# The second weight table of each expert tile copied by DMA instead of VectorE, in a routed mixture-of-experts kernel

## The chip, the core and the metric

The kernel runs on one core of one Trainium2 chip. The metric is the device time of one execution in microseconds, taken as the median of several executions; the profile is of one execution. The engines that matter here are TensorE (PE, its weight loads PEld), VectorE (DVE), ScalarE (ACT), GpSimd (POOL) and SyncE (SP), which here only issues DMAs.

## The reference

One layer on 32 x 256 tokens of 128 numbers. An adaptive layer norm, a linear attention with a running memory and a gated residual come first. The second half, where the change lies, is a mixture of eight experts, two per token:

```python
gate_probs = softmax(h @ Wg + bg)
topk_probs, topk_idx = top_k(gate_probs, 2)          # then normalised to sum 1
hid = gelu(einsum('bsd,edf->bsef', h, W1) + b1)      # D=128, F=512, E=8
y   = einsum('bsef,efd->bsed', hid, W2) + b2
x   = x + gb * einsum('bsed,bse->bsd', y, weights)   # weights: one-hot of the top two
```

The kernel computes each token's two experts only. All is in 32-bit floats; matrix products are split into a high and a low part (h and l), so that a product of two operands takes three matmuls: high by high, high by low, low by high.

## The kernel before

**Three stages.** Up to about 190 us the kernel runs the norm, the attention and the gating over 16 groups of tokens. For each group GpSimd scatters every token's row twice, with its destination, to the DRAM buffer `routed`, sorted by expert (line 414, 128 indirect DMAs of 128 rows). The split weight tables are made in this stage: `W1hl` and `W2hl` hold all eight experts' high and low parts in SBUF; the semaphore `split_lo` counts the parts that are ready. A small table (`tile_row`, `tile_exp`) then says for each of 71 tiles of 256 rows where it starts and which expert it belongs to. GpSimd still has scatters of line 414 to do when the second stage begins.

**The tile loop** (about 195 to 445 us) runs over `NTILE` = 71 tiles, unrolled, with a fixed order written out by hand on every engine. In its iteration n an engine works on tiles n, n-1, n-2 and n-3 at once:

- SyncE loads tile n from `routed` into `tin`, a ring of `SLOTS` = 8 places (`load_tile`, line 368, 132 KB). It waits first for `tile_out` of tile n-8, whose place it takes and whose destinations GpSimd reads from there. In tiles 8 to 15 it issues a write of padding rows (`put_pads`, line 292, 132 KB) ahead of each load. The row number is read from `tile_row` into a register first.
- TensorE transposes tile n (line 1201), multiplies tile n-1 by the W1 table in `W1s` (lines 1213 to 1215, 12 matmuls), tile n-2 by the W2 table in `W2s` (line 1226 with `gh`, 8 matmuls; line 1230 with `gl`, 4) and transposes the result of tile n-3 back (line 1239). The product of tile n-2 is "y"; its end is counted in `y_ps`.
- ScalarE takes the Gelu of tile n-1 from PSUM into `g` (line 594, four), casts it to the high part `gh` (line 599), then adds b2 to y of tile n-2 (line 605) and copies the result of tile n-3 to `ysb` (line 612).
- VectorE casts expert tables into the working buffers: `W2s` of tile n-1 (line 958, 128 x 1024, two buffers), subtracts `gl = g - gh` for tile n-2 (line 965), casts `th` of tile n (line 972), copies `W1s` of tile n (line 975), subtracts `tl` (line 979) and copies the biases `bs` (line 982). The expert's number is read from `tile_exp` into a register once per tile (line 973). The W2s cast waits until y of the tile two before is done, as it takes that buffer.
- GpSimd scatters each tile's 256 result rows to the DRAM buffer `y_rows` with two indirect DMAs (line 423), after `y_ready` from ScalarE. Their completion counts `tile_out`. These come behind all of line 414 in GpSimd's order.

**The tail** (from 454 us) reads `y_rows` back in 16 pieces of 512 KB into a ring of `YB` = 8 buffers `yb` laid over dead tensors (line 385); ScalarE (line 623) and VectorE (lines 996, 1001) weight the two experts' rows, GpSimd adds them to X (line 432) and SyncE stores the result (line 382). Load n+8 waits for `y_weighted` of piece n, and stores stand between the loads in SyncE's order.

Of the kernel before, what the change touches and what calls it, by code (L numbers as in the profile page):

```python
# [38 lines left out]
SLOTS = 8  # L39
YSLOTS = 4  # L40
NH = NCH // BC
YB = 8
WB = 4
# [51 lines left out]
def settle(engine):  # L95

    engine.nop(nofuse=True)
# [20 lines left out]
def build(nc, x, Wq, Wk, Wv, Wo, gate, M0, Wg, bg, W1, b1, W2, b2, c, wmod,  # L118
          c_square, c_small, c_dest, out, routed, y_rows):
    with ExitStack() as ctx:  # L120
# [32 lines left out]
        pairw = sb("pairw", [P, 2, NCH])  # L153
        stage = sb("stage", [P, 2, HALF])

# [38 lines left out]
        W1s = sb("W1s", [P, 2, 2, DFF], F32R)  # L194
        W2s = sb("W2s", [P, 2, FB, 2 * D], F32R)
        bs = sb("bs", [P, 4, FB + 1])
        th = sb("th", [P, 2, TR], F32R)
        tl = sb("tl", [P, 2, TR], F32R)
        g = stage[:, 0].rearrange("p (b f) -> p b f", b=2)

        def scratch(i, n):
            return stage[:, 1, i * 2 * P:i * 2 * P + n]

        whole_i = scratch(0, NSEG).bitcast(I32).rearrange("p (g e) -> p g e", e=NE)
        whole = scratch(1, NSEG + NE).rearrange("p (g e) -> p g e", e=NE)
        upto, first_row, jump = scratch(2, NSEG), scratch(3, NSEG + 1), scratch(4, NSEG)
        beyond = stage[:, 1, 5 * 2 * P:5 * 2 * P + 2 * NSEG].rearrange("p (i k) -> p i k", i=2)
        seg_i = scratch(7, 2).bitcast(I32)
# [5 lines left out]
        rows_flat = rows[:].rearrange("p r k c w -> p (r k c w)")  # L214
        yb = [part.rearrange("p (k c d) -> p k c d", k=2, c=BC) for half in (0, 1) for part in (
            rows_flat[:, 2 * half * 2 * BC * D:(2 * half + 1) * 2 * BC * D],
            rows_flat[:, (2 * half + 1) * 2 * BC * D:(2 * half + 2) * 2 * BC * D],
            stage[:, half, 0:2 * BC * D], stage[:, half, 2 * BC * D:4 * BC * D])]
        upd = [vS[:].rearrange("p b c d -> p b (c d)")[:, i].rearrange("p (c d) -> p c d", c=BC) for i in range(2)]
# [4 lines left out]
            "shift_ready", "ones_set", "cleared", "setup_done", "split_hi", "split_lo", "zeroed",  # L224
            "b_ps", "w1_copied", "w2_copied", "yT_ready", "yt_ps",
            "ln_var", "ln_log", "ln_sd", "ln_ready", "z1", "z2", "h_ready", "hT_ps", "hT_ready", "qk_ps", "v_ps",
# [75 lines left out]
        def _(sp):  # L302
# [50 lines left out]
            def load_tile(j):  # L353
# [14 lines left out]
                sp.dma_start(tin[:, j.place], tile_rows(row)).then_inc(tile_in[j.place], 16)  # L368
            straight(NTILE, SLOTS, load_tile)

# [262 lines left out]
        def _(dve):  # L633
# [316 lines left out]

            expert = {}

            def tile(n):
                j = n.back(1)
                b = j.place % 2
                if j.exists(NTILE):
                    at_least(dve, S["y_ps"], j.n - 1)
                    dve.tensor_copy(W2s[:, b], W2hl[:, bass.ds(expert.pop(j.n) * FB, FB), :]).then_inc(  # L958
                        S["w2_copied"], 1)
                j = n.back(2)  # L960
# [7 lines left out]
                if j.exists(NTILE):  # L968

                    dve.wait_ge(S["th_ps"], j.n + 1)  # L970
                    at_least(dve, S["mm1"], FB * (j.n - 1))
                    dve.tensor_copy(th[:, b, :], bank[b][:, 0:TR]).then_inc(S["th_ready"], 1)  # L972
                    e = dve.value_load(tile_exp[0:1, j.n:j.n + 1], min_val=0, max_val=NE - 1)
                    expert[j.n] = e
                    dve.tensor_copy(W1s[:, b].rearrange("p h f -> p (h f)"),  # L975
                                    W1hl[:, bass.ds(e, 1)].rearrange("p a h f -> p (a h f)")).then_inc(
                                        S["w1_copied"], 1)
                    dve.wait_ge(S["th_ready"], j.n * 2 + 1)
                    dve.tensor_tensor(tl[:, b, :], bank[b][:, 0:TR], th[:, b, :].bitcast(F32),
                                      ALU.subtract).then_inc(S["th_ready"], 1)  # L980
                    at_least(dve, S["yT_ready"], j.n - 3)
                    dve.tensor_copy(bs[:, j.place % 4, :],  # L982
                                    bT[:, bass.ds(e, 1), :].rearrange("p a f -> p (a f)")).then_inc(
                                        S["w1_copied"], 1)
# [19 lines left out]
        def _(pe):  # L1004
# [190 lines left out]
            def tile(n):  # L1195
# [22 lines left out]
                if j.exists(NTILE):  # L1218

                    y = bank[6 + b][:, 0:TR]  # L1220
                    pe.wait_ge(S["w2_copied"], j.n + 1)
                    pe.wait_ge(S["gh_ready"], j.n + 1)
                    at_least(pe, S["y_ready"], j.n - 1)
                    for f in range(FB):
                        for i in range(2):
                            pe.matmul(y, W2s[:, b, f, i * D:(i + 1) * D], gh[:, b, f * TR:(f + 1) * TR],  # L1226
                                      start=(f == 0 and i == 0), stop=False)
                    pe.wait_ge(S["gl_ready"], j.n + 1)
                    for f in range(FB):
                        ins = pe.matmul(y, W2s[:, b, f, 0:D], gl[:, b, f * TR:(f + 1) * TR],  # L1230
                                        start=False, stop=(f == FB - 1))
                    ins.then_inc(S["y_ps"], 1)
# [30 lines left out]
```

## Time and profile before

| | us |
|---|---|
| median of 3 runs | 494.84 |
| lowest, highest | 493.59, 496.06 |
| time of the profiled execution | 495.96 |
| its span, first to last instruction | 494.1 |
| VectorE busy | 415.3 (84%) |
| TensorE busy | 410.1 (83%) |
| ScalarE busy | 398.8 (81%) |
| GpSimd busy | 308.4 (62%) |

Busy shares are means over all three stages. To see what a tile costs, the reader looks at a stretch of the loop alone, in the views of windows, timeline and chain of waits. TensorE's granted clock is given as a share of 2.4 GHz: 1.00 or 0.50 (1.2 GHz). A timeline row gives start and duration of a record; neighbouring records of one engine overlap by some 0.1 us, as its instructions are pipelined. For SyncE a duration of several us with x2 spans two issues and the time between them.

### The profile page before, as it was taken

How to read it: one execution, taken by the hardware profiler on the slowest of the kernel's cores; microseconds unless marked ns; L12 is line 12 of the kernel's file. 1: busy time of each engine (PE TensorE's matmuls, PEld its weight loads, DVE VectorE, ACT ScalarE, POOL GpSimd, SP SyncE). 2: the span in 40 equal slices, each digit the busy share in tenths (PEclk: the TensorE clock that was granted, in tenths of full speed). 3: DMA queues.
4: the chain of work that ended last, by engine and by line, in shares of the span. 5: the costliest groups of instructions: out<-in, count | busy, mean ns of one | idle time of the engine just before them, and what ended most of it. 6: DMA issues, size and time to landing. Idle time of an engine off the chain costs nothing.

```text
span 494.1 us, 11331 instructions
## 1 busy us (share of the span) xinstructions
PE 410.1 (83%) x3136; PEld 363.2 (74%) x3136; DVE 415.3 (84%) x1347; ACT 398.8 (81%) x959; POOL 308.4 (62%) x295
## 2 busy tenths in 40 slices
PE   6989999999999742895999999999999999991000
PEld 2656776877777631895999999999999999980000
DVE  3779999999998745793999999999999999970794
ACT  3578999999998631694999999999999999990851
POOL 0002777777777777887655655655566557885474
PEclk8899999999999955797999999999999999996555
DMA  4995111111111113414433233322222332201998
GB/s 126 272 234 136 50 57 46 55 52 52 51 51 50 54 52 88 111 40 113 127 89 85 76 82 88 81 79 83 80 80 82 89 82 72 66 15 44 403 345 237
DMA packets 56172, 50.34 MB, mean 102 GB/s; under 512 B 8441, under 2 KB 45733, under 8 KB 56112
## 3 DMA queue, kind: packets, MB, share of 16 engines
q1 hardware_dynamic: 46704, 32.22, 23.7%
q0 software_dynamic: 8640, 17.06, 10.3%
q8 instruction: 25, 0.41, 0.4%
q10 hardware_dynamic: 768, 0.36, 0.3%
q14 instruction: 35, 0.29, 0.2%
HBM read 27.16 MB, written 23.37 MB: 102 GB/s over the span
## 4 chain that ended last, share of the span: by engine, by line
PE 57%; ACT 16%; DVE 9%; issue 9%; DMA 4%; POOL 1%; SPq 1%; POOLq 0%; DVEq 0%; ACTq 0%
PE bank L1226 9%; ACT stage L594 8%; PE bank L1230 4%; PE kv L1087 4%; PE bank L1071 3%; PE bank L1111 3%; PE bank L1131 3%; PE bank L1122 2%; PE kv L1213 2%; PE bank L1213 2%; PE bank L1215 2%; ACT att L605 2%; DVE bank L996 2%; PE kv L1215 2%; PE bank L1214 2%
## 5 line engine op out<-in xcount | busy, mean ns | idle before, releaser
L423 POOL DMA_INDIRECT y_rows<-hn,arena x142 | 150.3, 1059 | 82.2 <-ACT hn L612 56.9
L414 POOL DMA_INDIRECT routed<-rows,pos x128 | 136.6, 1067 | 81.9 <-DVE pos L780 43.2
L965 DVE TENSOR_TENSOR gl<-stage,gh 128x1024 fp32r<-128x1024 f32 x71 | 86.5, 1219 | 4.3 <-ACT gh L599 4.3
L1226 PE MATMUL bank<-gh,W2s 128*128 128x256 f32 x568 | 80.6, 284 | 1.2 <-ACT hn L612 1.2
L599 ACT ACTIVATE gh<-stage 128x1024 fp32r<-128x1024 f32 x71 | 75.4, 1062 | 2.3
L1226 PEld LDWEIGHTS bank<-gh,W2s 128*128 128x128 f32 x568 | 73.9, 190 | 1.5 <-issue 1.4
L594 ACT ACTIVATE stage<-kv,bs 128x256 f32<-128x256 f32 x144 | 56.7, 476 | 9.4 <-PE kv L1215 9.1
L958 DVE CAST W2s<-W2hl 128x1024 fp32r x71 | 49.3, 694 | 13.2 <-PE bank L1230 4.4
L594 ACT ACTIVATE stage<-bank,bs 128x256 f32<-128x256 f32 x140 | 55.2, 476 | 5.7 <-PE bank L1215 5.3
L975 DVE CAST W1s<-W1hl 128x1024 fp32r x71 | 48.6, 684 | 0.9 <-issue 0.9
L1230 PE MATMUL bank<-gl,W2s 128*128 128x256 f32 x284 | 45.9, 284 | 0.0
L1213 PE MATMUL kv<-th,W1s 128*128 128x256 f32 x144 | 44.3, 308 | 1.4 <-DVE bs L982 1.4
L1213 PE MATMUL bank<-th,W1s 128*128 128x256 f32 x140 | 43.4, 310 | 0.0
L1215 PE MATMUL kv<-th,W1s 128*128 128x256 f32 x144 | 41.1, 286 | 0.0
L1214 PE MATMUL kv<-tl,W1s 128*128 128x256 f32 x144 | 40.9, 284 | 0.0
L1215 PE MATMUL bank<-th,W1s 128*128 128x256 f32 x140 | 40.2, 287 | 0.0
L1214 PE MATMUL bank<-tl,W1s 128*128 128x256 f32 x140 | 39.9, 285 | 0.0
L1230 PEld LDWEIGHTS bank<-gl,W2s 128*128 128x128 f32 x284 | 39.3, 190 | 0.2 <-DVE gl L965 0.2
L1201 PE MATMUL bank<-square,arena 128*128 128x128 f32 x142 | 28.2, 282 | 9.8 <-DMA arena<-routed 9.8
L972 DVE CAST th<-bank 128x256 fp32r<-128x256 f32 x71 | 29.7, 418 | 7.5 <-PE bank L1201 7.5
L605 ACT ACTIVATE att<-bank,bs 128x256 f32<-128x256 f32 x71 | 32.5, 457 | 2.4 <-PE bank L1230 2.4
L457 ACT ACTIVATE rows<-X,rs 128x128 f32<-128x128 f32 x64 | 26.3, 482 | 8.9 <-DVE rs L703 8.9
(187 smaller groups left out, 1028.0 us busy)
## 6 DMA issues: line engine op xcount, KB each, us to landing
arena<-routed SPq DMA_DIRECT2D x71, 132.0 KB, 2.3
X<-in_L_attn_x SPq DMA_DIRECT2D x64, 64.0 KB, 2.3
rows<-y_rows SPq DMA_DIRECT2D x8, 512.0 KB, 7.2
stage<-y_rows SPq DMA_DIRECT2D x8, 512.0 KB, 6.7
out<-X SPq DMA_DIRECT2D x12, 256.0 KB, 6.2
y_rows<-hn,arena POOLq DMA_INDIRECT x142
W1hl<-in_L_ffn_W SPq DMA_DIRECT2D x2, 1024.0 KB, 6.6
routed<-rows,pos POOLq DMA_INDIRECT x128, 2.3
```

What stands on the lines that cost most here:

```text
L414: pool.indirect_dma_start(routed, bass.IndirectOffsetOnAxis(pos[:, n % RB, k * BC + j:k * BC + j + 1], 0), rows[:, n % RB, k, j, :], None) ...
L423: pool.indirect_dma_start(y_rows, bass.IndirectOffsetOnAxis(tin[:, j.place, h, D:D + 1].bitcast(I32), 0), ysb[:, j.place % YSLOTS, h, :], ...
L594: act.activation(g[:, b, f * TR:(f + 1) * TR], bank[2 + 2 * b + f // 2][:, f % 2 * TR:(f % 2 + 1) * TR], ACT.Gelu, bias=bs[:, j.place % 4, ...
L599: act.activation(gh[:, b, :], g[:, b, :], ACT.Copy).then_inc(S["gh_ready"], 1)
L958: dve.tensor_copy(W2s[:, b], W2hl[:, bass.ds(expert.pop(j.n) * FB, FB), :]).then_inc(S["w2_copied"], 1)
L965: dve.tensor_tensor(gl[:, b, :], g[:, b, :], gh[:, b, :].bitcast(F32), ALU.subtract).then_inc(S["gl_ready"], 1)
L975: dve.tensor_copy(W1s[:, b].rearrange("p h f -> p (h f)"), W1hl[:, bass.ds(e, 1)].rearrange("p a h f -> p (a h f)")).then_inc(S["w1_copied ...
L1213: pe.matmul(hid, w1h, th[:, b, :], start=True, stop=False)
L1214: pe.matmul(hid, w1h, tl[:, b, :], start=False, stop=False)
L1215: pe.matmul(hid, w1l, th[:, b, :], start=False, stop=True).then_inc(S["mm1"], 1)
L1226: pe.matmul(y, W2s[:, b, f, i * D:(i + 1) * D], gh[:, b, f * TR:(f + 1) * TR], start=(f == 0 and i == 0), stop=False)
L1230: ins = pe.matmul(y, W2s[:, b, f, 0:D], gl[:, b, f * TR:(f + 1) * TR], start=False, stop=(f == FB - 1))
```

## The change

The copy of the second table `W2s` moves from VectorE to SyncE's DMA queue: `copy_w2(j)` reads the expert's number from `tile_exp` into a register of SyncE and issues one DMA of 128 partitions x 4 KB (512 KB) from `W2hl` to `W2s`, both in SBUF. `W2s` has three buffers instead of two, each with a semaphore of its own (`w2_copied0` to `w2_copied2`). In SyncE's order the copy for tile n-3 stands right ahead of the load of tile n; it waits for `y_ps` of tile n-6, which used the buffer. SyncE also waits for `split_lo` ahead of the first load. To make room for the third buffer, `stage` (which holds `g` and small scratch tables) becomes 1024 words per partition shorter, and the tail's ring `YB` goes from 8 buffers to 7. The first table `W1s` stays with VectorE.

```diff
-YB = 8
+W2RING = 3
+W2LAG = 3
+YB = 7
...
-        stage = sb("stage", [P, 2, HALF])
+        stage = sb("stage", [P, HALF + 2 * BC * D])
...
-        W2s = sb("W2s", [P, 2, FB, 2 * D], F32R)
+        W2s = sb("W2s", [P, W2RING, FB, 2 * D], F32R)
...
-            straight(NTILE, SLOTS, load_tile)
+            def copy_w2(j):
+                b = j.n % W2RING
+                at_least(sp, S["y_ps"], j.n - W2RING + 1)
+                settle(sp)
+                e = sp.value_load(tile_exp[0:1, j.n:j.n + 1], min_val=0, max_val=NE - 1)
+                sp.dma_start(W2s[:, b].bitcast(F32).rearrange("p f d -> p (f d)"), W2hl[:, bass.ds(e * FB, FB), :].bitcast(F32).rearrange(
+                    "p f d -> p (f d)")).then_inc(S[f"w2_copied{b}"], 16)
+
+            def feed(n):
+                j = n.back(W2LAG)
+                if j.exists(NTILE):
+                    copy_w2(j)
+                if n.exists(NTILE):
+                    load_tile(n)
+            sp.wait_ge(S["split_lo"], 2 * NE)
+            straight(NTILE + W2LAG, SLOTS, feed)
...
             def tile(n):
-                j = n.back(1)
-                b = j.place % 2
-                if j.exists(NTILE):
-                    at_least(dve, S["y_ps"], j.n - 1)
-                    dve.tensor_copy(W2s[:, b], W2hl[:, bass.ds(expert.pop(j.n) * FB, FB), :]).then_inc(
-                        S["w2_copied"], 1)
...
-                    pe.wait_ge(S["w2_copied"], j.n + 1)
+                    pe.wait_ge(S[f"w2_copied{j.n % W2RING}"], 16 * (j.n // W2RING + 1))
+                    w2 = W2s[:, j.n % W2RING]
...
-                            pe.matmul(y, W2s[:, b, f, i * D:(i + 1) * D], gh[:, b, f * TR:(f + 1) * TR],
+                            pe.matmul(y, w2[:, f, i * D:(i + 1) * D], gh[:, b, f * TR:(f + 1) * TR],
```

SyncE, from the load of tile 8 to the padding write ahead of the load of tile 9 (`padpos` holds the row of the padding):

```order
@@ -65,4 +89,8 @@
 L368 ISA
 L368 DMA arena<-routed 128x2x132
+L375 TENSOR_LOAD tile_exp [waits y_ps]
+L375 ISA x2
+L376 ISA
+L376 DMA W2s<-W2hl 128x1024
 L291 TENSOR_LOAD padpos [waits rows_out0,pads_ready]
 L291 ISA x2
```

The copy of tile 6 stands between that load and the padding write, so from tile 8 to 15 SyncE issues three DMAs per tile instead of two, and one behind the other.

VectorE, one tile in the middle of the loop, from the copy of the first table to the next tile's `th`. Before:

```order
L975 COPY W1s<-W1hl 128x1024
L979 TENSOR_TENSOR tl<-bank,th 128x256 [waits th_ready]
L982 ISA [waits yT_ready]
L982 COPY bs<-bT 128x5
L958 ISA [waits y_ps]
L958 COPY W2s<-W2hl 128x1024
L965 TENSOR_TENSOR gl<-stage,gh 128x1024 [waits y_ps,gh_ready]
L972 CAST th<-bank 128x256 [waits mm1,th_ps]
```

After, the same place:

```order
L983 COPY W1s<-W1hl 128x1024
L987 TENSOR_TENSOR tl<-bank,th 128x256 [waits th_ready]
L990 ISA [waits yT_ready]
L990 COPY bs<-bT 128x5
L974 TENSOR_TENSOR gl<-stage,gh 128x1024 [waits y_ps,gh_ready]
L981 CAST th<-bank 128x256 [waits mm1,th_ps]
```

The subtraction `gl` now follows the bias copy directly; nothing else changes place on VectorE.

## Rows read from the trace of the kernel before

**Rows 1.** The page's part 1: busy us, share of the span, instructions.
```profile
PE 410.1 (83%) x3136; PEld 363.2 (74%) x3136; DVE 415.3 (84%) x1347; ACT 398.8 (81%) x959; POOL 308.4 (62%) x295
```

**Rows 2.** Chain of waits, 300 to 320 us: shares by line.
```profile
by line: PE bank L1226 28.8%; PE bank L1230 14.3%; PE bank L1215 7.3%; PE bank L1213 7.3%; PE kv L1213 7.2%; PE kv L1215 7.2%; PE kv L1214 7.2%; PE bank L1214 7.1%; PE bank L1239 7.1%; PE bank L1201 7.1%
```

**Rows 3.** Windows: us; busy (count) PE, PEld, DVE, ACT, POOL; clock; DMA share; GB/s.
```profile
310.00:348.00 38.00, 38.00 (x323) 38.00 (x322) 36.44 (x68) 37.51 (x82) 22.34 (x23) 1.00 0.30 83
```

**Rows 4.** Timeline, one tile: start, us, engine, line, operation, count, idle before.
```profile
319.27 1.07 ACT L599 ACTIVATE gh<-stage 128x1024 fp32r<-128x1024 f32 x1
319.75 0.98 POOL L423 DMA_INDIRECT y_rows<-hn,arena  x1 [0.30 <-issue]
...
319.88 0.69 DVE L958 CAST W2s<-W2hl 128x1024 fp32r x1
...
320.49 1.22 DVE L965 TENSOR_TENSOR gl<-stage,gh 128x1024 fp32r<-128x1024 f32 x1
...
321.44 1.12 PE L1226 MATMUL bank<-gh,W2s 128*128 128x256 f32 x8
...
321.78 0.99 POOL L423 DMA_INDIRECT y_rows<-hn,arena  x1 [1.05 <-ACT hn L612]
321.96 0.69 DVE L975 CAST W1s<-W1hl 128x1024 fp32r x1
...
322.58 1.06 ACT L599 ACTIVATE gh<-stage 128x1024 fp32r<-128x1024 f32 x1
...
322.80 3.74 SPq L368 DMA_DIRECT2D arena<-routed  x2
```

**Rows 5.** Timeline, the hole before tile 8.
```profile
222.56 0.98 POOL L423 DMA_INDIRECT y_rows<-hn,arena  x1 [0.30 <-issue]
...
225.58 0.38 SPq L368 DMA_DIRECT2D arena<-routed  x1
...
226.80 0.40 SPq L292 DMA_DIRECT2D routed<-padrow  x1
...
227.86 0.69 PE L1201 MATMUL bank<-square,arena 128*128 128x128 f32 x2 [5.12 <-DMA arena<-routed]
```

**Rows 6.** Timeline, second and third tile, ScalarE, VectorE and GpSimd.
```profile
204.97 1.06 ACT L599 ACTIVATE gh<-stage 128x1024 fp32r<-128x1024 f32 x1
...
206.00 0.69 DVE L958 CAST W2s<-W2hl 128x1024 fp32r x1
206.10 1.41 POOL L414 DMA_INDIRECT routed<-rows,pos  x1 [0.30 <-issue]
...
206.60 1.22 DVE L965 TENSOR_TENSOR gl<-stage,gh 128x1024 fp32r<-128x1024 f32 x1
...
210.05 1.22 DVE L965 TENSOR_TENSOR gl<-stage,gh 128x1024 fp32r<-128x1024 f32 x1
...
210.56 1.76 POOL L414 DMA_INDIRECT routed<-rows,pos  x1 [0.30 <-ACT hn L612]
...
211.52 0.68 DVE L975 CAST W1s<-W1hl 128x1024 fp32r x1
```

**Rows 7.** Windows, the tail's loads.
```profile
461.00:465.00 4.00, 0.00 (x0) 0.00 (x0) 3.93 (x12) 3.79 (x13) 2.52 (x2) 0.50 1.05 406
```

**Rows 8.** Landing times of line 385 (512 KB loads of the tail).
```profile
DMA to landing us min/median/max: 4.2/6.8/9.3
```

**Rows 9.** Chain of waits, in order of time: start, us, what.
```profile
235.46 0.96 PE bank L1226 x8
```

**Rows 10.** Timeline of the tail, group 13.
```profile
479.45 1.24 ACT L623 ACTIVATE bank<-rows,pairw 128x128 f32<-128x128 f32 x4 [2.47 <-DMA rows<-y_rows]
...
482.61 1.12 DVE L996 SCALAR_TENSOR_TENSOR bank<-rows,pairw,bank 128x128 f32<-128x128 f32 x4
```

**Rows 11.** Windows, while TensorE has nothing to do, and after.
```profile
226.00:227.00 1.00, 0.00 (x0) 0.00 (x0) 0.00 (x0) 0.00 (x0) 0.70 (x2) 0.75 0.40 73
229.00:230.00 1.00, 1.00 (x6) 1.00 (x6) 0.68 (x3) 0.07 (x1) 0.70 (x2) 0.50 0.18 66
```

More of the change, by code:

```diff
@@ L198, in build @@
         tl = sb("tl", [P, 2, TR], F32R)
-        g = stage[:, 0].rearrange("p (b f) -> p b f", b=2)
+        g = stage[:, 0:HALF].rearrange("p (b f) -> p b f", b=2)
         def scratch(i, n):
-            return stage[:, 1, i * 2 * P:i * 2 * P + n]
+            return stage[:, HALF + i * (NSEG + NE):HALF + i * (NSEG + NE) + n]
         whole_i = scratch(0, NSEG).bitcast(I32).rearrange("p (g e) -> p g e", e=NE)
@@ L206, in build @@
         upto, first_row, jump = scratch(2, NSEG), scratch(3, NSEG + 1), scratch(4, NSEG)
-        beyond = stage[:, 1, 5 * 2 * P:5 * 2 * P + 2 * NSEG].rearrange("p (i k) -> p i k", i=2)
+        beyond = scratch(5, 2 * NSEG).rearrange("p (i k) -> p i k", i=2)
         seg_i = scratch(7, 2).bitcast(I32)
@@ L214, in build @@
         rows_flat = rows[:].rearrange("p r k c w -> p (r k c w)")
[L215 to L218, printed above, removed]
+        yb = [part[:, i * 2 * BC * D:(i + 1) * 2 * BC * D].rearrange("p (k c d) -> p k c d", k=2, c=BC)
+              for part, count in ((rows_flat, 4), (stage, 3)) for i in range(count)]
         upd = [vS[:].rearrange("p b c d -> p b (c d)")[:, i].rearrange("p (c d) -> p c d", c=BC) for i in range(2)]
@@ L224, in build @@
             "shift_ready", "ones_set", "cleared", "setup_done", "split_hi", "split_lo", "zeroed",
-            "b_ps", "w1_copied", "w2_copied", "yT_ready", "yt_ps",
+            "b_ps", "w1_copied", "w2_copied0", "w2_copied1", "w2_copied2", "yT_ready", "yt_ps",
             "ln_var", "ln_log", "ln_sd", "ln_ready", "z1", "z2", "h_ready", "hT_ps", "hT_ready", "qk_ps", "v_ps",
@@ L949, in _ @@
             dve.tensor_tensor(pairw[:, 1, :], pairw[:, 1, :], pairw[:, 0, :], ALU.mult).then_inc(S["w_ready"], 1)
-            expert = {}
             def tile(n):
-                j = n.back(1)
-                b = j.place % 2
-                if j.exists(NTILE):
-                    at_least(dve, S["y_ps"], j.n - 1)
-                    dve.tensor_copy(W2s[:, b], W2hl[:, bass.ds(expert.pop(j.n) * FB, FB), :]).then_inc(
-                        S["w2_copied"], 1)
                 j = n.back(2)
@@ L973, in tile @@
                     e = dve.value_load(tile_exp[0:1, j.n:j.n + 1], min_val=0, max_val=NE - 1)
-                    expert[j.n] = e
                     dve.tensor_copy(W1s[:, b].rearrange("p h f -> p (h f)"),
@@ L1229, in tile @@
                     for f in range(FB):
-                        ins = pe.matmul(y, W2s[:, b, f, 0:D], gl[:, b, f * TR:(f + 1) * TR],
+                        ins = pe.matmul(y, w2[:, f, 0:D], gl[:, b, f * TR:(f + 1) * TR],
                                         start=False, stop=(f == FB - 1))
```

## The prediction

> **What bounds the kernel now.** The page's busy times come first, and they mislead: VectorE 84%, TensorE 83%, ScalarE 81% [rows 1]. VectorE leads, and the change takes work from it, so the question is who paces the loop over the 71 expert tiles, which fills 195 to 445 us. The chain of waits between 300 and 320 us is all TensorE: every line in it is one of its matmuls or transposes [rows 2]. The windows view agrees: TensorE is busy 38.00 of 38.00 us at full clock (1.00, 2.4 GHz), VectorE 36.44 [rows 3]. One tile takes 3.31 us, from one split of ScalarE (gh, line 599) to the next, 322.58 - 319.27 [rows 4]. ScalarE, at 37.51 of 38 us, is as full. So TensorE and ScalarE each fill the 3.31 us, and a lighter VectorE shortens no tile.
>
> What can move is the edges: the one big hole in the loop, SyncE's queue, and the tail. The hole: TensorE has nothing to do until 227.86, when tile 8 is transposed; its load was issued at 225.58, because its slot of tin is free only once GpSimd has scattered the outputs of tile 0, whose second half GpSimd began at 222.56 [rows 5]. GpSimd is late since it is still scattering routed rows.
>
> **Part 1: 71 casts of W2s leave VectorE.** Each is 0.69 us [rows 4], 49 us in all. Worth on the path: zero in the steady loop. The subtraction gl then starts when gh is ready instead of behind the cast: gh ends at 319.27 + 1.07 = 320.34, gl starts at 320.49 now, about 320.38 then, 0.11 us earlier. gl's reader on TensorE does not wait for it, so that brings nothing by itself; what is next is TensorE.
>
> But GpSimd's scatters depend on where VectorE's instructions lie. A free one takes 0.97 to 0.99 us [rows 4]. The one at 206.10 took 1.41: it began inside the W2s cast (206.00 to 206.69) and ended 0.82 after it, although gl ran from 206.60. The one at 210.56 took 1.76: it began inside gl (210.05 to 211.27) and ended at 212.32, 0.12 after the cast of W1s, 211.52 to 212.20 [rows 6]. So I read two points: 0.12 us after its start a scatter is held by a running cast or gl until that ends; 0.72 later it is held by a running cast, not by gl; it ends 0.12 after that. The next starts 0.30 later. The Trainium skill, "SBUF — State Buffer", section "SBUF: two separate sides", says that a two-port VectorE copy locks GpSimd out of descriptor writing, and two SBUF inputs lock out only its reads of SBUF; the rows fit both halves. Read alone, that rule promises that GpSimd gains from the change; this is rival 1.
>
> Now with the new times. gh of tile 1 ends at 204.97 + 1.06 = 206.03, so gl starts at 206.07, not 206.60. GpSimd's scatter at about 206.1 reaches its first point at 206.23, inside gl: held until 207.29, and then at 208.01 by the cast of W1s (it starts 1.47 after gl, as 321.96 - 320.49 in [rows 4]: 207.54 to 208.22), end 208.34, not 207.51. From there two scatters per tile run in step with VectorE, one of them held as at 210.56. Stepped through to the stall, with 0.97 for free ones, the scatters of tile 0 end at 225.2, not 222.56 + 0.98 = 223.54: **+1.7 us**. Bounds: one place gained in that step instead of lost, half a tile, -1.7; as much again lost, +3.3. I take +1.7, as the model gives the end of both held scatters in [rows 6] within 0.02 us.
>
> In the steady loop GpSimd starts at 321.78, its first point is 321.90; the W1s cast moves from 321.96 to 321.85 and may now hold it. Then its second scatter ends up to 1.9 us later. It has room: tile loads go out 7 tiles ahead of use. Cost zero, but it shortens the time left for the copies (part 2).
>
> **Part 2: 71 copies of 512 KB on SyncE's queue.** No row shows a copy inside SBUF. Its landing: floor from a tile load of 132 KB, 227.86 - 225.58 = 2.3 us [rows 5], plus the other 380 KB at 406 GB/s [rows 7], 0.9: 3.2. Top from the 512 KB loads of the tail: 4.2 the quickest, 6.8 the median, these in a full queue [rows 8]. The DMA engines are 0.30 busy in the steady loop [rows 3], more in the first tiles; I take 4.5. (The Trainium skill, "DMA: Bandwidth & Descriptors", "Where 436 GB/s comes from": the fabric's 435 GB/s binds inside SBUF; 1.2 us for 512 KB, by that a landing of 3.2 after the same start, no cost at all below; no run here shows it yet.)
>
> Steady loop: copy j is queued behind the load of tile j + 2. That load goes out at 322.80, 2.07 after the scatter that ended at 320.73 [rows 4], the copy 1.2 later at 324.0, and with GpSimd 1.9 late at 325.9. The y that starts at 321.44 is that of tile j-3 [rows 4], so y(j) starts at 321.44 + 3 x 3.31 = 331.4. So 5.5 to 7.4 us are there for 4.5: **0**. SyncE issues two DMAs per tile, 2 x 1.2 = 2.4 of 3.31 us: it keeps up.
>
> Except in tiles 8 to 15, where it also issues a padding write each. Load to padding takes 226.80 - 225.58 = 1.22 us [rows 5]; three of them are 3.6 us per tile against 3.31. Copy(6) is one behind load(8); copy(13) is 22 steps behind it: 26.4 us. TensorE starts y(7) at 235.46 [rows 9], 9.9 after load(8), so y(13) at 9.9 + 6 x 3.31 = 29.7. Left for the landing: 3.3 us, needed 4.5: **+1.2 us** (0 at 3.2, +3.5 at 6.8). It is not made up, as TensorE has no slack. At the start, copies 0 to 2 go out from about 196.5 us, one load between each two; y(0) follows the two first tiles' W1 matmuls, some 7 us later: covered, though the DMA engines are busier there.
>
> **Part 3: ring of 7 in the tail, wait for split_lo.** The wait for split_lo is met long before the first load. Load n+7 in place of n+8 goes out one group later. The latest now is group 13: ScalarE takes it up at 479.45, as it lands, and is done 1.24 later; VectorE comes to it at 482.61 [rows 10], 1.9 us to spare. Then group 12 has that place in the queue and is needed one group, nearly 1.8 us, earlier. About **+0.2**, at most +2, if each later one loses that much. The stores are the same bytes through a full queue.
>
> Sum: 0 + 1.7 + 1.2 + 0.2 = +3.1 us. Against the profiled execution (span 494.1, time 495.96) that is 499.1; that execution is 1.1 above the median of 494.84, so **497.9** for the median.
>
> **Rivals.** 1. GpSimd gains. For it: each held scatter that a W2s cast held (206.10) is freed, and the skill's rule. Against: gl moves into the freed place. If it gains half a tile: -1.7 + 1.2 + 0.2, 494.5. If TensorE then resumes at 226.2, it is before the clock falls: the granted clock is 0.75 in 226 to 227, with TensorE at 0.00 us busy, and 0.50 (1.2 GHz) in 229 to 230 [rows 11]. The stretch from 227.86 to 235.46 is 7.6 us; at full clock 4 transposes and yt (0.66), 24 matmuls of W1s (2.88) and 12 of W2s (1.44) take 5.0. Then a further -2.6: 491.9, faster.
> 2. The copies starve TensorE through the loop: decides from a landing of 5.5 us (7.4 where GpSimd isn't late). Each us above costs a sixth per tile, as the load ahead of the copy waits for a tile six before it: landing 6.8, some 55 tiles x 1.3/6 = +12, or less as GpSimd recovers; with part 1 about 505. For it: the queue is shared with tile loads. Against: the share of 0.30. Slower.
> 3. VectorE paced the tile after all. Then the tile falls to what ScalarE needs, by [rows 3] 3.31 x 37.51/38 = 3.27 us at best: 71 x 0.04 = -3.0, with the three losses 494.9. Against it: TensorE's 38.00 of 38.00.
> 4. The change does not do what it says: a copy lands right after its wait and VectorE still carries its cast; excluded, the order shows the cast gone.
>
> **How the numbers follow.** What a measurement of this kernel can tell from no change is about 0.5%, 2.5 us: 492.4 to 497.3. The forecast case (both losses at the start, 496 to 501) 0.50, of which 0.32 lie above 497.3. Start neutral or better by half a tile, clock as before (494 to 496.5): 0.25. Clock kept, rival 1 in full: 0.08. Rival 2: 0.14. Rival 3 alone: 0.03. Faster 0.08, same 0.18 + 0.25 + 0.03 = 0.46, slower 0.32 + 0.14 = 0.46. The range leaves out rival 1 in full and the upper part of rival 2: 493.6 to 502.5.
>
> **What would show it.** Tile period 3.31, TensorE busy throughout. The scatter at 206.1 longer than 1.41, tile 8's load near 227.3. Copies landing in 4 to 5 us. TensorE waiting for W2s in tiles 11 to 13 and nowhere else. GpSimd without its 1.05 us pauses in the loop. Wrong if the load of tile 8 goes out before 225.6, if a wait for a copy returns every tile, or if tiles get shorter.

## The result, and the profile after

| | before | after |
|---|---|---|
| median, us | 495.45 | 500.31 |
| lowest, highest | 493.42, 496.75 | 499.00, 502.87 |
| runs | 6 | 6 |
| profiled execution: time, span | 495.96, 494.1 | 499.00, 497.0 |

The changed kernel is slower: ratio 1.011 (95% interval 1.008 to 1.014), +4.9 us. The forecast of 497.9 lay 2.4 us below it; the range, up to 502.5, holds it. (0.6 of the 2.4 come from the kernel before, 495.45 here against 494.84 in the runs of the forecast.) The profiled execution after was the quickest of its six, so its +2.9 us of span understates the median.

VectorE has its 71 casts less, and the page shows it at once: 373.7 us in 1276 instructions, where [rows 1] had 415.3 us in 1347. (That is 41.6 us and not 71 x 0.69 = 49, since each cast's record overlapped its neighbour's by about 0.1 us, and busy time counts the overlap once.) Part 1 of the page after:

```profile
PE 410.0 (82%) x3136; PEld 361.6 (73%) x3136; DVE 373.7 (75%) x1276; ACT 398.5 (80%) x959; POOL 308.8 (62%) x295
```

To see where the time went, the span is cut at three events found in both traces: the load of tile 0, the transposes of tile 8 (the end of the hole), the first load of the tail.

| stretch, us | before | after | difference |
|---|---|---|---|
| start to load of tile 0 | 193.03 | 190.68 | -2.35 |
| load of tile 0 to transposes of tile 8 | 34.83 | 34.43 | -0.40 |
| transposes of tile 8 to first load of the tail | 226.17 | 230.65 | +4.48 |
| first load of the tail to the end | 40.07 | 41.24 | +1.17 |

The first row varies by itself: over the kernels below it lies between 190.7 and 193.0, though only two of them add anything to that stage (the matmuls of the clock experiments). Without it the sum is +5.25, near the +4.9 of the medians. So the loss is in the loop, after tile 8. The windows view says in which part of it; its columns are those of [rows 3]. Before:

```profile
234.00:242.00 8.00, 8.00 (x70) 8.00 (x69) 7.74 (x14) 7.44 (x18) 5.10 (x5) 1.00 0.45 123
...
262.00:400.00 138.00, 138.00 (x1167) 137.78 (x1167) 131.71 (x252) 135.95 (x292) 83.05 (x84) 1.00 0.30 82
```

After:

```profile
234.00:242.00 8.00, 6.99 (x55) 6.31 (x54) 5.23 (x10) 6.59 (x16) 6.55 (x5) 1.00 0.75 228
242.00:250.00 8.00, 7.19 (x56) 6.65 (x56) 5.50 (x10) 6.38 (x15) 4.09 (x5) 1.00 0.69 232
250.00:258.00 8.00, 6.78 (x51) 6.14 (x52) 5.51 (x10) 6.17 (x15) 4.47 (x5) 1.00 0.71 235
262.00:400.00 138.00, 138.00 (x1169) 138.00 (x1168) 107.08 (x207) 135.93 (x293) 80.77 (x84) 1.00 0.71 241
```

From 262 to 400 us both kernels keep TensorE busy without a gap, with the DMA share up from 0.30 to 0.71 and VectorE down by 24.6 us: no tile got shorter, none longer. Between 234 and 258 us TensorE lost 1.01 + 0.81 + 1.22 = 3.0 us; before it was busy throughout there. Idle time counts only what lies beyond the last record's end, so it understates the loss. By count TensorE ran 55 + 56 + 51 = 162 matmuls in these 24 us, against 70 in each 8 us before, 48 fewer; at 8 us for 70 that is 5.5 us. What it waited for stands in its rows of the timeline, after:

```profile
235.86 1.22 PE L1235 MATMUL bank<-gh,W2s 128*128 128x256 f32 x8 [0.34 <-DMA W2s<-W2hl]
...
238.16 0.44 PE L1209 MATMUL bank<-square,arena 128*128 128x128 f32 x2 [0.37 <-DMA arena<-routed]
...
242.78 0.44 PE L1209 MATMUL bank<-square,arena 128*128 128x128 f32 x2 [1.07 <-DMA arena<-routed]
...
250.28 0.44 PE L1209 MATMUL bank<-square,arena 128*128 128x128 f32 x2 [0.31 <-DMA arena<-routed]
...
254.65 0.44 PE L1209 MATMUL bank<-square,arena 128*128 128x128 f32 x2 [0.50 <-DMA arena<-routed]
...
256.88 1.22 PE L1235 MATMUL bank<-gh,W2s 128*128 128x256 f32 x8 [0.35 <-DMA W2s<-W2hl]
```

Four of the six waits are for a tile load (`arena<-routed`), not for a weight copy, and they make 2.25 of the 2.94 us. (They are those of tiles 11, 12, 14 and 15; the two for a copy are those of tiles 8 and 13.) Both are issued by SyncE, in tiles 8 to 15 with a padding write between them. SyncE's timeline after, from the load of tile 8 to that of tile 11:

```profile
222.85 0.39 SPq L368 DMA_DIRECT2D arena<-routed  x1
224.03 0.52 SPq L376 DMA_DIRECT2D W2s<-W2hl  x1
225.37 0.40 SPq L292 DMA_DIRECT2D routed<-padrow  x1
227.30 0.38 SPq L368 DMA_DIRECT2D arena<-routed  x1
228.47 0.50 SPq L376 DMA_DIRECT2D W2s<-W2hl  x1
229.79 0.41 SPq L292 DMA_DIRECT2D routed<-padrow  x1
231.38 0.39 SPq L368 DMA_DIRECT2D arena<-routed  x1
...
235.51 0.38 SPq L368 DMA_DIRECT2D arena<-routed  x1
```

From load to load it takes 231.38 - 227.30 = 4.1 us, and again 235.51 - 231.38 = 4.1 (4.45 for the first pair, 4.18 on average up to the load of tile 15), while a tile takes 3.31. Its steps are 1.2 (load to copy), 1.3 (copy to padding) and 1.6 (padding to load). In the whole of 222 to 262 us SyncE waited for a semaphore once, ahead of the load of tile 8; after that it issues without a pause and falls behind. The chain of waits says the same: SyncE's own instructions carry it, up to the DMA that TensorE waits for. Chain after, pieces between 246 and 258 us:

```profile
246.84 0.71 SPq L367
...
249.17 0.50 SPq L376
...
251.04 0.59 SPq L367
...
253.58 3.25 DMA W2s<-W2hl
256.88 1.22 PE bank L1235 x8
```

L367 is the load of the tile's row number into a register, which takes 0.71 and 0.59 us in these pieces; the last copy lands 3.25 us after its issue.

How late each tile becomes can be read off TensorE's transposes in the timeline: start of those of tile 8 + k, less the start of those of tile 8, less k x 3.31 us.

| k | 1 | 3 | 5 | 7 | 9 | 12 | 30 |
|---|---|---|---|---|---|---|---|
| before | 2.46 | 2.47 | 2.48 | 2.49 | 2.50 | 2.51 | 2.55 |
| after | 1.74 | 3.12 | 4.64 | 6.37 | 7.21 | 7.22 | 7.27 |

Before, nothing is lost after the first step (that step is at half clock). After, 5.5 us are lost between tile 9 and tile 17, about 0.7 a tile, the same 5.5 as by the count of matmuls, and nothing from then on. The loads up to that of tile 15 stand behind a padding write, the later ones do not.

### The profile page after: what moved, and what is told of

The parts are those of the page before. It is cut to its first block, busy times and chain, and to the rows that moved or that the text cites. A ratio compares the mean times of both kernels' runs of the same rounds, so it can differ in the third digit from the quotient of the medians.

```text
span 497.0 us, 11612 instructions
## 1 busy us (share of the span) xinstructions
PE 410.0 (82%) x3136; PEld 361.6 (73%) x3136; DVE 373.7 (75%) x1276; ACT 398.5 (80%) x959; POOL 308.8 (62%) x295
## 4 chain that ended last, share of the span: by engine, by line
POOL 29%; issue 27%; ACT 22%; DVE 8%; PE 4%; DMA 4%; SPq 4%; POOLq 1%; ACTq 0%; DVEq 0%
POOL routed L431 25%; ACT stage L611 14%; ACT att L622 4%; POOL y_rows L440 4%; DVE bank L1004 3%; ACT hn L629 2%; DVE vS L1009 1%; DMA arena<-routed 1%; SPq L367 1%; DMA y_rows<-hn,arena 1%; DMA rows<-y_rows 1%; DMA X<-in_L_attn_x 1%; DMA W2s<-W2hl 1%; DVE Mst L728 1%; SPq L368 0%
## 5 line engine op out<-in xcount | busy, mean ns | idle before, releaser
L431 POOL DMA_INDIRECT routed<-rows,pos x128 | 135.8, 1061 | 79.9 <-DVE pos L797 41.2
L1223 PE MATMUL kv<-th,W1s 128*128 128x256 f32 x144 | 41.2, 286 | 0.0
L1095 PE MATMUL kv<-wqkv,arena 128*128 128x160 f32 x128 | 30.6, 336 | 0.0
```

Source lines behind the costliest of these rows:

```text
L431: pool.indirect_dma_start(routed, bass.IndirectOffsetOnAxis(pos[:, n % RB, k * BC + j:k * BC + j + 1], 0), rows[:, n % RB, k, j, :], None) ...
L1223: pe.matmul(hid, w1l, th[:, b, :], start=False, stop=True).then_inc(S["mm1"], 1)
```

## Experiments

The theory after the result: **SyncE's time per tile, in the eight tiles with padding writes, is the new bound.** The rivals: the bytes of the copies (their landing), the missing VectorE casts (GpSimd's phase and the length of the hole), the ring of 7 in the tail, and TensorE's clock after the hole. Intervals are 95%, each kernel against runs of the kernel before on the same chip.

**The casts without their successor.** The kernel before, with the W2s casts left out after the first two tiles and no copy in their place, so that later tiles are multiplied by those two tables (lines shortened here; TensorE's wait for a cast is capped at two likewise).

```diff
-                    at_least(dve, S["y_ps"], j.n - 1)
-                    dve.tensor_copy(W2s[:, b], W2hl[...]).then_inc(S["w2_copied"], 1)
+                    if j.n < 2:
+                        dve.tensor_copy(W2s[:, b], W2hl[...]).then_inc(S["w2_copied"], 1)
```

> The kernel before with the casts of W2s left out but for the first two tiles; all later tiles are multiplied by those two tables, so that part of the computation is left out. No DMA in its place. It shows what VectorE's relief is worth alone. Theory (TensorE and ScalarE pace the tile): period 3.31 as before, whole within 2 us of before; what moves is the hole before tile 8, by the phase of GpSimd's scatters, up to 1.7 us either way. Rival (VectorE paced): period 3.27, 3 us faster.

Measured: 495.27 us, ratio 1.0006 (0.998 to 1.003). Its window:

```profile
262.00:400.00 138.00, 138.00 (x1169) 138.00 (x1168) 106.91 (x210) 136.00 (x293) 112.70 (x84) 1.00 0.30 82
```

Taking the casts away with nothing in their place gains nothing that the interval (1 us either way, roughly) can show, and no tile is shorter. So the price of the change is that of its other parts. A second thing is seen here: GpSimd's 84 scatters take 112.7 us where they took 83.05 before, 1.34 us each instead of 0.99. In this execution they were held all through the loop, and TensorE's 138.00 us show that nobody waited for them.

**A quarter of each copy.** The changed kernel, each copy from the fourth on moves 128 of its 512 KB. What is left out is three quarters of each table; SyncE's order and count of instructions stay.

```diff
+                part = FB if j.n < W2RING else 1
-                sp.dma_start(W2s[:, b]..., W2hl[:, bass.ds(e * FB, FB), :]...)
+                sp.dma_start(W2s[:, b, 0:part]..., W2hl[:, bass.ds(e * FB, part), :]...)
```

> The changed kernel, but each copy from tile 3 on moves only the first 128 of the 512 KB; the rest of the table stays as it was, so that part of the data is left out. Same count of DMAs on SyncE. Theory (SyncE's time per instruction sets its 4.1 us per tile): pitch of the loads of tiles 9 to 15 stays at 4.0 to 4.2 us, whole within 1 us of the changed kernel. Rival (the bytes in flight hold SyncE back or delay what it waits for): pitch falls to 3.6 us or less, whole 2 to 4 us faster than the changed kernel.

Measured: 496.97 us, 1.0050 (1.0027 to 1.0073). The theory's expectation was missed: the whole is 3.4 us below the changed kernel, not within 1, and the pitch (load to load) is 3.8 us, between the 4.0 of the theory and the 3.6 of the rival. Three quarters of the bytes gone take away two thirds of the loss, so the bytes count. But no weight copy is waited for any more, and TensorE still waits for tile loads. Waits of TensorE, 222 to 262 us, in this kernel (us in total, times, longest; the 5.1 is the hole):

```profile
PE bank L1210 <- DMA arena<-routed: 6.2, 3, 5.1
```

And SyncE's own pace has changed. Its timeline in this kernel:

```profile
227.97 0.38 SPq L368 DMA_DIRECT2D arena<-routed  x1
229.14 0.50 SPq L377 DMA_DIRECT2D W2s<-W2hl  x1
230.47 0.41 SPq L292 DMA_DIRECT2D routed<-padrow  x1
231.76 0.39 SPq L368 DMA_DIRECT2D arena<-routed  x1
```

Load to load is 3.8 us instead of 4.1; the step from padding to load is 1.29 instead of 1.6. The bytes act, in good part, through SyncE's register loads, of the row number (L367) and of the expert (L375). Groups of instructions at these lines (duration in ns, min/median/max), with whole copies:

```profile
L367 SPq TENSOR_LOAD <-tile_row x71: 262/274/865, 189.7 to 432.5; - x71
L375 SPq TENSOR_LOAD <-tile_exp x71: 263/522/827, 193.6 to 437.7; - x71
```

with quarter copies:

```profile
L367 SPq TENSOR_LOAD <-tile_row x71: 262/269/492, 190.5 to 430.6; - x71
L375 SPq TENSOR_LOAD <-tile_exp x71: 262/269/600, 194.6 to 435.9; - x71
```

In the tiles with padding writes it is the one of L367 that is slow: behind the padding write it takes 0.56 to 0.71 us in the chain of the changed kernel and 0.27 (once 0.36) here. In the steady loop it is that of L375, whose median falls from 0.52 to 0.27 us. The issue of the copy itself takes 0.50 us with 512 KB and with 128.

**The padding writes spread.** The changed kernel with the eight padding writes ahead of the loads of tiles 16, 20, ... 44, instead of 8, 9, ... 15.

```diff
-                if SLOTS <= j.n < SLOTS + NE:
-                    put_pads(sp, (j.n - SLOTS,))
+                if j.n % 4 == 0 and 2 * SLOTS <= j.n < 2 * SLOTS + 4 * NE:
+                    put_pads(sp, ((j.n - 2 * SLOTS) // 4,))
```

> The changed kernel with one edit: the eight padding writes of SyncE stand ahead of the loads of tiles 16, 20, ..., 44 instead of 8 to 15. Theory (SyncE's queue, three DMAs per tile of 4.1 us against a tile of 3.31, costs the 4.5 us between tile 8 and the tail): the stretch from tile 8's transposes to the first load of the tail falls from 230.6 to 226 to 227 us, the whole about 4 us below the changed kernel, within 1.5 us of the kernel before. Rival (the 512 KB copies themselves slow the other transfers, wherever the padding stands): the stretch stays at 229 to 231, gain under 1.5 us.

Measured: 496.63 us, 1.0028 (1.0003 to 1.0053). Not one byte less is moved and not one instruction less issued, and +4.9 us become +1.1. The stretch from tile 8 to the tail falls to 228.16 us, less far than the 226 to 227 expected.

**Both at once**, spread writes and quarter copies:

> The changed kernel with the padding writes spread and each copy from tile 3 on cut to 128 of 512 KB (the rest of the table stays as it was: part of the data is left out). The fourth corner to changed, quarter and spread. Theory (a queue that falls behind by the pitch times eight tiles less a slack of some 2 us): with spread padding nothing is behind, so the bytes matter little: stretch from tile 8 to the tail 226 to 227 us, whole 0.2 to 0.5 us above the kernel before, from the ring of 7. Rival (bytes cost by themselves, 3.3 us, wherever the padding is): 493 to 494.

Measured: 494.57 us, 0.9986 (0.9969 to 1.0003). The stretch is 225.01 us. Both are below what the theory expected (226 to 227 us, 0.2 to 0.5 us above the kernel before): fewer bytes help even where the padding writes are spread.

**The spread alone, in the kernel before** (the same edit there):

> The kernel before with its padding writes spread likewise, no copies by DMA. Theory: its queue has room (loads wait for GpSimd), so the time stays within 0.5 us of the kernel before. Rival (the padding burst costs the kernel before as well): 1 us or more faster.

Measured: 495.37 us, 1.0001 (0.998 to 1.002). Moving the padding writes is no gain in itself, as expected.

**The changed kernel once more**, unedited, beside these two:

> The changed kernel once more, unedited, beside the next two on one chip. Theory: 1.0 to 1.1% above the kernel before, pitch of the loads of tiles 9 to 15 at 4.1 us, stretch from tile 8 to the tail 230 to 231 us.

Measured: 500.34 us, 1.010 (1.008 to 1.012), stretch 231.02 us, as in the first runs. So the four medians over the kernel before of their own job:

| | copies of 512 KB | copies of 128 KB |
|---|---|---|
| padding writes in tiles 8 to 15 | +4.9 | +1.5 |
| padding writes spread | +1.1 | -0.9 (not clear of 0) |

The two edits do not add: spreading takes away 3.8, the quarter copies 3.4, both 5.8. They act on one queue, by fewer instructions in a row or by quicker ones. But each still brings something beside the other: 2.4 us the spreading with short copies, 2.0 the short copies with spread writes (0.6 to 3.6 by the intervals). So about 2 us of the bytes' price are not the crowding of tiles 8 to 15. The lateness by tiles, read as above, one profiled execution of each:

| k | 1 | 3 | 5 | 7 | 9 | 12 | 30 |
|---|---|---|---|---|---|---|---|
| changed, again | 1.56 | 2.91 | 4.87 | 6.35 | 7.53 | 7.55 | 7.60 |
| quarter copies | 2.43 | 2.44 | 3.91 | 4.15 | 4.39 | 4.39 | 4.45 |
| spread | 1.45 | 1.47 | 2.17 | 2.18 | 3.65 | 3.66 | 4.79 |
| both | 1.56 | 1.56 | 1.57 | 1.58 | 1.59 | 1.60 | 1.64 |
| before, spread | 1.76 | 1.87 | 1.87 | 1.88 | 1.89 | 1.89 | 1.93 |

With whole copies and spread writes three steps are left, each with one wait of TensorE: 0.42 us for a tile load at k = 4, 1.08 for a copy at k = 9, 0.81 for a copy between k = 12 and 30. In the chain of that at k = 9:

```profile
252.30 4.60 DMA W2s<-W2hl
...
256.95 1.22 PE bank L1235 x8
```

That copy landed in 4.6 us, and the one at 282.82 us in 4.96, against the 3.25 of the changed kernel's chain. It is not the padding write that makes them slow. Read from the semaphores' updates in the traces, the copies of the changed kernel that stand between the loads and the padding writes of tiles 8 to 15 landed in 2.9 to 3.25 us; over all its 71 the median is 3.2 and the slowest 5.15, in the steady loop, where there are no padding writes. In the spread kernel it is 3.3, and up to 5.1. A landing that is now and then 1.5 to 2 us longer is therefore the second price of the copies, paid wherever SyncE is not far enough ahead; why some are longer was not found.

**The ring of the tail.** The kernel before with `YB = 7` and the shorter `stage`, nothing else of the change:

> The kernel before with the tail part of the change alone: ring of 7 buffers instead of 8 and the shorter stage. Theory (the tail's extra 1.2 us in the changed profile come from the ring): tail from the first load to the end 41.2 us instead of 40.1, the whole +1.2 us. Rival (the tail's length varies by that much from run to run): 40.1, the whole within 0.3 us.

Measured: 495.83 us, 1.0003 (0.9986 to 1.002). And the changed kernel with spread writes and an eighth buffer again, laid over the first half of `gh`, which is dead by then:

```diff
-YB = 7
+YB = 8
...
+        yb.append(gh[:, 0, :].bitcast(F32).rearrange("p (k c d) -> p k c d", k=2, c=BC))
```

> The changed kernel with the padding writes spread over tiles 16 to 44 and the tail's ring back at 8 buffers (the eighth laid over gh, which is dead by then). Theory (the ring of 7 accounts for what its profiles show, 0.9 us of the tail): tail from its first load to the end 40 us, 0.9 us below the run with spread padding alone, 495.8. Rival (the ring costs nothing, as the 0.3 us of the run with the ring of 7 alone says): same time as with spread padding alone, 496.6.

Measured: 496.42 us, 1.0021 (1.0001 to 1.0042), which is 1.3 us above the kernel before of its own job, where the spread kernel was 1.1 above. In the profiles the tail takes 40.1 to 41.2 us in the six kernels with seven buffers and 39.6 to 40.7 in the seven with eight: 0.7 between the means, with the two sets overlapping. Of the medians, the ring alone gives 0.3, not clear of zero, and the eighth buffer put back brings nothing. Both fit the rivals' expectations, not the 0.9 to 1.2 of the theory. The cost is between 0 and 1 us; these runs cannot say more. In this kernel there is one late copy too. Chain of the spread kernel with eight buffers:

```profile
254.47 5.09 DMA W2s<-W2hl
...
259.60 1.22 PE bank L1236 x8
```

**Copies issued a tile earlier** (the same kernel, the copy for tile n-2, instead of n-3, ahead of the load of tile n):

```diff
-W2LAG = 3
+W2LAG = 2
```

> The last one, and each copy stands one tile earlier in SyncE's order: the copy for tile n-2 ahead of the load of tile n, so the copy for tile 6 goes out ahead of the load that waits for GpSimd in the hole before tile 8. Theory (what is left, 1.9 us of waits of TensorE for a copied table, comes from copies queued behind a load that waits for GpSimd): these waits go, and the time is within 0.5 us of the kernel before, 495.0 to 496. Rival (the copy now waits longest for y and holds the loads back instead): TensorE waits for tile loads, 497 or more.

Measured: 497.13 us, 1.0033 (1.0009 to 1.0058), 0.7 us above the one with 3: no gain, and a loss is not clear. The profile shows what the rival expected. No copy is waited for any more, but TensorE waits three times for a tile load (1.1 us), and SyncE, which in the changed kernel did not wait for y in this stretch, now does so. Waits of SyncE in this kernel, 262 to 400 us:

```profile
SPq L99 <- PE bank L1240: 13.4, 25, 1.3
```

A copy put ahead of its load holds that load back until y is done.

**The clock after the hole.** The kernel before, with dummy matmuls of TensorE ahead of the transposes of tile 8 (and 19 at the end of the first stage):

```diff
+                    if j.n == SLOTS:
+                        at_least(pe, S["th_ready"], j.n * 2 - 2)
+                        keep_clock(18, b)
```

> The kernel before with matmuls of ones whose result nobody reads, to keep TensorE busy where it has nothing to do: 10 after the counts, 9 after the table, 18 ahead of tile 8. Theory (the half clock in 228 to 233 us costs 2.6 us, and in 198 to 202 us some 1.6 more): clock at 1.00 after the hole, whole 2.5 to 4 us below the kernel before. Rival (ScalarE and the tile loads set these stretches, not the clock): under 1 us.

Measured: 494.86 us, 0.9995 (0.997 to 1.002), where 2.5 to 4 us of gain were expected. The clock was granted at 1.00 up to 227 us, with TensorE idle from 224.6 to 227.8, and fell all the same once tile 8 ran. Windows of this kernel (PE busy first, granted clock third from the end):

```profile
226.00:227.00 1.00, 0.00 (x0) 0.00 (x0) 0.00 (x0) 0.00 (x0) 0.81 (x1) 1.00 0.36 62
...
229.00:230.00 1.00, 1.00 (x7) 1.00 (x6) 1.00 (x3) 0.64 (x2) 0.82 (x1) 0.50 0.39 86
```

The half clock lasted some 3 us instead of some 7, and the first step of the lateness fell from 2.46 to 1.54 us; but in this profile the stretch from the load of tile 0 to tile 8 was 36.49 us instead of 34.83, with 24 scatters of GpSimd in it instead of 22. What a kept clock is worth was therefore not measured here.

The same dummies in the spread kernel with eight buffers and lag 2:

> The three mends of SyncE's order and of the tail on the changed kernel, plus the idle matmuls of the run before. Theory: the two gains add, 492 to 493; it equals the kernel before with the idle matmuls, as the copies by DMA free VectorE, which paces nothing. Rival (with the edges mended VectorE's relief shows): 1.5 us or more below that one.

Measured: 497.5 us, 1.0050 (1.0028 to 1.0072), where 492 to 493 us were expected. Here TensorE was idle for 1.1 us only before tile 8 (225.5 to 226.6), and the clock did stay:

```profile
229.00:230.00 1.00, 1.00 (x10) 0.88 (x8) 0.39 (x2) 0.97 (x3) 0.69 (x2) 1.00 0.59 147
...
262.00:400.00 138.00, 134.65 (x1129) 133.23 (x1127) 103.40 (x201) 131.55 (x283) 78.86 (x81) 1.00 0.71 239
```

and it brought nothing: TensorE, earlier by the first step (0.63 late at k = 1), then ran into tile loads in the middle of the loop, 3.35 us of gaps in 138. In the chain of this kernel one such load takes twice the 2.3 us of [rows 5]:

```profile
309.82 4.74 DMA arena<-routed
314.60 0.44 PE bank L1215 x2
```

The lag of 2 has a part in this: SyncE waits for y 23 times in this window, 17.2 us in all, and the same kernel without the dummies has 0.80 us of gaps there. How much more comes of TensorE being nearer to the loads was not separated. A faster start did not become a faster loop in this kernel; whether it would with the lag of 3 no run shows.

## Why the prediction was right or wrong

**Direction and range.** The forecast case (losses at the edges, nothing in the steady loop) came true, and slower by over 0.5% had 0.46. But of the sum +3.1 = 0 + 1.7 + 1.2 + 0.2 only the first term stood. By the profiles the second was -0.4 instead of +1.7, and the third some +4.5 instead of +1.2. That the total came out near, and inside the range, is in part luck: two errors of opposite sign, and an upper end that was opened for slow landings and rival 2, neither of which came.

**Part 1, steady loop: 0, right.** The period stayed at 3.31, TensorE 138.00 of 138.00 us. GpSimd's scatters stayed free: its pauses of 1.05 us are still there, where I had said they would go, though VectorE's cast begins just behind the scatter's start. After:

```profile
320.44 0.97 POOL L440 DMA_INDIRECT y_rows<-hn,arena  x1 [1.07 <-ACT hn L629]
320.50 0.68 DVE L983 CAST W1s<-W1hl 128x1024 fp32r x1
```

In the two executions where scatters were held (no casts; both edits) it cost nothing, as said.

**Part 1, start: +1.7, wrong in sign.** The hole ended 0.4 us sooner, counted from the load of tile 0. The load of tile 8 went out at 222.85 us, which the forecast had named as a sign of being wrong (before 225.6); 2.35 us of that are the earlier first stage. The transposes of tile 8 in the timeline after:

```profile
225.11 0.69 PE L1209 MATMUL bank<-square,arena 128*128 128x128 f32 x2 [4.98 <-DMA arena<-routed]
```

That a scatter can be held at two points was right. In the trace after:

```profile
207.68 1.89 POOL L431 DMA_INDIRECT routed<-rows,pos  x1 [0.30 <-issue]
...
211.14 1.75 POOL L431 DMA_INDIRECT routed<-rows,pos  x1 [0.30 <-issue]
```

and VectorE's rows beside the last:

```profile
210.61 1.23 DVE L974 TENSOR_TENSOR gl<-stage,gh 128x1024 fp32r<-128x1024 f32 x1 [0.75 <-ACT gh L616]
...
212.09 0.68 DVE L983 CAST W1s<-W1hl 128x1024 fp32r x1
```

The scatter of 211.14 starts inside `gl`, which ends at 211.84; its second point is at 211.84 + 0.72 = 212.56, inside the cast, which ends at 212.77; its end at 212.89, as measured. (By the Trainium skill, "SBUF — State Buffer", "A bandwidth-pool intuition that's wrong (but worth ruling out)", a held DMA goes on some 115 ns after VectorE's end; the 0.12 here agrees.) Over the thirteen traces the rules of the forecast give the end of 239 of 263 scatters between 195 and 226 us within 0.06 us, but of only 1194 of 1553 between 230 and 430. With the first point at the scatter's start instead of 0.12 us later, and all else as it was, it is 249 of 263 and 1543 of 1553. So the first point was placed 0.12 us too late. That changes nothing for the scatter of 206.1, inside `gl` either way, but it is why the scatters of the loop stayed free: one starts at 320.44 and the cast at 320.50. What failed is the starting phase: I took GpSimd's scatter to start "at about 206.1", as before, but its phase against the tile loop is set by the end of the first stage, which moves by 2 us from one execution to the next. One cannot step a model through from one trace's phase. In nine profiled executions without the casts this stretch took 33.5 to 34.6 us. In the four with them it took 34.69, 34.83 (twice) and 36.49. The holding of scatters in it adds up to 4.6 to 5.2 us against 5.3 to 6.2. So rival 1 was right in sign, but small: 0.2 to 0.4 us in the two profiles of the changed kernel, instead of the 1.7 it was given, and no median shows it. Its further 2.6 for the clock did not come: the granted clock was at 0.50 before the transposes began. Of the parts of the change this is the only one that looks like a gain.

**Part 2, landing: 4.5, too long.** In tiles 8 to 15 the copies landed in 2.9 to 3.25 us, and over the loop in 3.2 at the median: the floor of the estimate, 3.2, was the rule, and the 4 to 5 us that were forecast the exception (4.60, 4.96 and 5.09 in the chains of the spread kernels). The Trainium skill, "DMA: Bandwidth & Descriptors", "Where 436 GB/s comes from", names the fabric's 435 GB/s as what binds inside SBUF; the landing of 3.2 us that the prediction worked out from it is an estimate. The trace agrees with it at the median, and not in the slow ones. With the landing that was measured, the forecast's own sum gives 0 for these tiles. Its +1.2 had the right sign for a wrong reason.

**Part 2, tiles 8 to 15: +1.2, the step that failed.** That SyncE falls behind there was forecast; what it makes late, and by how much, was not. The loss is 5.5 and 6.0 us in the two profiles of the changed kernel, some 4.5 net. Two errors, both in "three of them are 3.6 us per tile". First, one step of 1.22 us, load to padding, was taken for all three; they measured 1.2, 1.3 and 1.6. The padding to load step lengthened since the register load behind the padding write takes 0.56 to 0.71 us with 512 KB copies in flight, and 0.27 to 0.36 with 128 KB. Before the change the step was 1.26 (timeline of before):

```profile
230.34 0.40 SPq L292 DMA_DIRECT2D routed<-padrow  x1
231.60 0.38 SPq L368 DMA_DIRECT2D arena<-routed  x1
```

Second, only the copies were followed to their use, not the loads, though they stand in the same queue. The load of tile 15 went out at 252.10, 29.25 us after that of tile 8, and landed at 254.65. TensorE, 2.26 after the load of tile 8, would have wanted it 7 x 3.31 = 23.17 and the half-clock loss of 1.74 later: 27.17 after that load. 31.80 - 27.17 = 4.6 us late, which is 6.37 - 1.74 in the table. At 3.6 a tile the load of tile 15 would have landed at 7 x 3.6 + 2.55 = 27.75, only 0.6 us late; at 4.1 each tile loses 0.8. So even the forecast's own pitch, carried through to the loads, gave a loss. The forecast pitch lay within a tenth of the period, where the price is steep: the range covered an error of the landing, and none of the pitch. The copy for tile 13 went out 30.7 us after the load of tile 8, not 26.4. TensorE waited for the copies of tiles 8 and 13, not 11 to 13, and for four tile loads, which the forecast had not named.

**Part 2, steady loop: 0, right, with less room than said.** Two DMAs take 2.9 us of SyncE per tile, not 2.4, of 3.31. Rival 2, copies starving TensorE through the loop, did not occur in the changed kernel. (Its time of about 505 is not the sum of its terms, 494.8 + 11.9 + 1.7 + 0.2 = 508.6; the 3.6 between were put down to GpSimd's recovery, without a working.)

**Part 3: +0.2.** Between 0 and 1, as above. The group that is late is one earlier now: ScalarE waited 2.67 us for the load at 479.56, then 0.59 and 0.29 for the last two.

```profile
479.56 2.53 ACT L640 ACTIVATE bank<-stage,pairw 128x128 f32<-128x128 f32 x8 [2.67 <-DMA stage<-y_rows]
...
482.68 1.24 ACT L640 ACTIVATE bank<-rows,pairw 128x128 f32<-128x128 f32 x4 [0.59 <-DMA rows<-y_rows]
...
484.21 1.24 ACT L640 ACTIVATE bank<-rows,pairw 128x128 f32<-128x128 f32 x4 [0.29 <-DMA rows<-y_rows]
```

**Rival 3**, VectorE pacing the tile, is out: 24.6 us less of it in a window moved nothing, and the kernel without the casts is at 1.0006.

**What stays open.** Why spread writes with quarter copies come out 0.9 us below the kernel before (fewer held scatters would fit, but the interval touches 1). Why some copies land in 4 to 5 us. And why the spread kernel's profile lost 3.3 us between k = 1 and 30 where its median is only 1.1 above the kernel before: one profile against ten runs.

## What to carry to other kernels

An engine that only issues DMAs has a time budget too: before giving it work, list its instructions per tile in the tightest stretch of the program, not the steady one, time each kind of step between issues from the trace, and compare the sum with the period. If it exceeds it, follow everything in that queue to its use, the old transfers as well as the new, since a queue that falls behind makes all of them late. Moving occasional work (here eight padding writes) out of the stretch where the queue is fullest brought back 3.8 of 4.9 us without taking anything away.

## What the runs showed of the hardware

- SyncE pays 1.2 to 1.6 us for each DMA whose address comes from a register: a register load of 0.27 us, 0.15 us of arithmetic, some 0.3 us of short instructions, and the issue. The issue of a copy inside SBUF takes 0.50 us, with 512 KB as with 128, that of a 132 KB load 0.38.
- SyncE's register load from SBUF slows while large copies inside SBUF are in flight: median 0.52 us at line 375 (0.46 in the second profile), and up to 0.87 at line 367; with copies of 128 KB the medians of both are 0.27. (Before the change 0.27, at most 0.57.) So the bytes of the copies slow the engine that issues them.
- A copy of 512 KB inside SBUF landed in 2.9 to 5.15 us, median 3.2, over the 71 of the changed kernel. A 132 KB padding write ahead of it is not what makes it slow: in tiles 8 to 15, with one in each tile, all landed within 3.25.
- A GpSimd scatter can be held twice by VectorE: at its start, by a cast or by the subtraction with two inputs that runs then, and at 0.84 us (0.72 after the end of a first hold), by a cast alone. It ends 0.12 later, and takes up to 1.89 instead of 0.97 us. This gives 1543 of 1553 ends in the loops of thirteen traces.
- A granted clock of 1.00 during idle time does not promise the same for what follows: with dummies in the hole and 3.2 us idle behind them it was still 1.00 at 226 to 227 us, and 0.50 at 229 to 230 with TensorE fully busy. With 1.1 us idle, in the other kernel with dummies, it stayed at 1.00.
